# Softmax row sums of a 16-head attention: ScalarE's accumulator or a column of ones in the value matmul

**Trace summary.** How to read it: one execution, slowest core, us unless ns; L and a number is a source line. 1 busy time by engine, 2 the same in 40 slices (tenths; PEclk the granted TensorE clock), 3 DMA queues, 4 the chain that set the end, 5 groups by cost and what they waited for, 6 DMA issues and landing times.

```text
span 416.0 us, 7019 instructions; the slowest of 8 cores (406.1 to 416.0 us)
## 1 busy us (share of the span) xinstructions
PE 340.1 (82%) x2310; PEld 281.7 (68%) x2310; DVE 330.7 (80%) x804; ACT 224.6 (54%) x541; POOL 161.1 (39%) x141
## 2 busy tenths in 40 slices
PE   0300877769999969979679999999999999988996
PEld 0100654547788969866567888888888888675886
DVE  2899698576684854766988999999999989866786
ACT  2183789757634514236535666666655655653642
POOL 1399950000000304225353555445555533430354
PEclk9999999699999969968978999999999999999999
DMA  6699300000000000292121222612222222000001
GB/s 142 223 320 336 77 2 2 1 2 2 0 2 2 1 2 1 65 344 62 40 50 27 50 53 50 239 42 50 53 50 53 51 53 50 2 2 1 0 2 51
DMA packets 10947, 26.54 MB, mean 64 GB/s; under 512 B 2328, under 2 KB 3744, under 8 KB 10272
## 3 DMA queue, kind: packets, MB, share of 16 engines
q1 hardware_dynamic: 10912, 26.10, 21.7%
HBM read 17.71 MB, written 0.52 MB: 44 GB/s over the span
## 4 chain that ended last, share of the span: by engine, by line
PE 54%; DVE 30%; ACT 7%; issue 6%; DMA 2%; DVEq 0%; ACTq 0%
PE bank L1482 10%; PE bank L1546 7%; PE bank L1574 6%; PE bank L1519 5%; PE bank L1591 5%; PE bank L1085 4%; PE bank L1561 4%; PE bank L1113 3%; DVE c_probs L1418 3%; DVE a_nmax L664 3%; PE bank L1904 2%; ACT a_probs L593 2%; DMA xres<-x 2%; DVE ln_rstd L143 1%; DVE a_k_pad L648 1%
## 5 line engine op out<-in xcount | busy, mean ns | idle before, releaser
L1239 POOL TENSOR_TENSOR c_w_lo<-c_w_raw,c_high 128x512 fp32r<-128x512 f32 x32 | 45.7, 1434 | 99.1 <-ACT c_high L1233 99.1
L1276 POOL TENSOR_TENSOR c_turn<-c_raw,cosT 128x512 f32<-128x512 f32 (+2 forms) x34 | 47.0, 1384 | 94.3 <-DVE c_qkT L1393 66.0
L1418 DVE TENSOR_SCALAR c_probs<-c_probs,c_rsum 128x128 f32<-128x128 f32 (+1 forms) x64 | 52.4, 860 | 0.0
L1306 ACT ACTIVATE c_raw<-bank,c_bias 128x512 f32<-128x512 f32 (+2 forms) x34 | 22.5, 663 | 49.9 <-PE bank L1482 49.8
L1482 PE MATMUL bank<-c_xT,c_high 128*128 128x512 f32 (+2 forms) x144 | 46.0, 404 | 2.4 <-ACT c_raw L1306 1.7
L1546 PE MATMUL bank<-c_qkT 128*128 128x256 f32 (+3 forms) x128 | 44.9, 460 | 0.7 <-DVE c_qkT L1393 0.7
L1574 PE MATMUL bank<-c_pT,c_v 128*128 128x512 f32 (+2 forms) x192 | 42.9, 335 | 0.8 <-DVE c_zT L1429 0.5
L593 ACT ACTIVATE a_probs<-bank,a_nmax 128x128 f16<-128x128 f32 (+1 forms) x64 | 33.3, 527 | 14.0 <-DVE a_nmax L664 13.5
L1323 ACT ACTIVATE c_probs<-bank,c_nmax 128x256 f32<-128x256 f32 (+1 forms) x64 | 33.3, 522 | 13.1 <-DVE c_nmax L1406 12.9
L1406 DVE TENSOR_REDUCE c_nmax<-bank 128x1 f32<-128x256 f32 (+1 forms) x64 | 30.7, 483 | 8.2 <-PE bank L1548 8.2
L1423 DVE TENSOR_TENSOR c_pT<-bank,c_pT 128x512 fp32r<-128x512 f32 (+1 forms) x64 | 30.7, 480 | 7.7 <-ACT c_pT L1331 7.5
(11 more groups left out here) (238 smaller groups left out, 929.5 us busy)
## 6 DMA issues: line engine op xcount, KB each, us to landing
c_w_raw<-in_c SPq DMA_DIRECT2D x2, 4096.0 KB, 23.1
c_cross<-c_raw SPq DMA_DIRECT2D x60, 128.0 KB, 2.3
b_gu_raw<-in_b SPq DMA_DIRECT2D x2, 1408.0 KB, 15.5
b_dn_raw<-in_b SPq DMA_DIRECT2D x1, 1664.0 KB, 21.8
d_up_raw<-in_d SPq DMA_DIRECT2D x1, 1024.0 KB, 5.7
d_dn_raw<-in_d SPq DMA_DIRECT2D x1, 1024.0 KB, 7.6
xres<-x SPq DMA_DIRECT2D x1, 512.0 KB, 6.7
out<-xres SPq DMA_DIRECT2D x4, 128.0 KB, 1.8
```

The lines of the kernel that those rows point to most:

```text
L1239: pool.tensor_tensor(head_low(h)[:, cols], head_raw(h)[:, cols], head_high(h)[:, cols].bitcast(F32), ALU.subtract).then_inc(w_lo, 1)
L1276: pool.tensor_tensor(turn[:, j, cols], raw[:, h % 2, j, cols], cosT[:, cols], ALU.mult).then_inc((first_cos if first else qk_cos)[j], 1)
L1418: dve.tensor_scalar(pr, pr, c_rsum[:, h % 2, i:i + 1], None, ALU.mult).then_inc(c_probs_ready[i], 1)
```

**Starting point.**

- time, median of 3 (us): 416.1 (415.6 to 416.87)
- profiled execution: time, span of its slowest core (us): 417.69, 416.0
- spans of the 8 cores (us): 406.1 to 416.0
- PE, DVE, ACT, POOL busy (share of the span): 82%, 80%, 54%, 39%
- 55 to 66 us: PE, DVE, ACT busy (us of 11): 8.50, 10.14, 10.05
- 80 to 123 us: PE, DVE, ACT busy (us of 43): 37.03, 29.92, 25.64
- PE clock granted, 73 to 80 us and 80 to 123 us: 0.56, 0.99

**Computes.**

```python
x = x + attn0(layernorm(x)); x = x + moe0(layernorm(x))
x = x + attn1(layernorm(x)); x = x + moe1(layernorm(x))

# attn0, in f16 with rmsnorm and rope on q and k
logits = einsum('btgrh,bsgh->bgrts', qg, k) * head_scale
logits = where(causal, logits, float32.min)
probs = softmax(logits, axis=-1).astype(float16)
out = einsum('bgrts,bsgh->btgrh', probs, v).reshape(b, s, d)
return out @ wo + bo
```

**Change tried.** The value weights and biases get one more column per group (16 + 1 values). Its weights are zero and GpSimd sets its bias to 1, so that the value matmul of 17 columns also gives the row sum. ACT's exponential loses its accumulator. DVE takes the reciprocals from PSUM. 16 heads x 2 tiles x 17 columns don't fit a PSUM bank of 512, so head 15 goes to columns 478 to 511 of bank 5, which the transposes of odd units use as well, up to column 447; PE waits for DVE's reads of them before unit 17's transposes.

```diff
+VW0 = HD0 + 1
+QKV0 = QK0 + G0 * VW0
+ZW0 = 2 * (H0 - 1) * VW0
...
+    a_z_last = bank[5][:, BANK - 2 * VW0:BANK].rearrange("p (k d) -> p k d", d=VW0)
...
+    def a_z_most(u):
+        return bank[6 + u][:, 0:ZW0].rearrange("p (h k d) -> p k h d", k=2, d=VW0)
...
-        pool.tensor_copy(b16[:], a_b_in[:]).then_inc(b16_ready, 1)
+        chain.step(pool.tensor_copy(b16[:], a_b_in[:]))
+        chain.done()
+        pool.memset(b16[:, QK0:QKV0].rearrange("p (g d) -> p g d", d=VW0)[:, :, HD0:VW0], 1.0).then_inc(b16_ready, 1)
...
-                               a_ps_s(n, k)[:, 0:TRI[2 * u + k]], ACT.Exp, bias=a_nmax[:, n % 2, k:k + 1],
-                               accum_out=a_sums[:, 2 * u + k, h:h + 1]).then_inc(a_probs_ready, 1)
+                               a_ps_s(n, k)[:, 0:TRI[2 * u + k]], ACT.Exp,
+                               bias=a_nmax[:, n % 2, k:k + 1]).then_inc(a_probs_ready, 1)
...
-        dve.wait_ge(a_probs_ready, 2 * H0 * (u + 1))
-        chain.step(dve.reciprocal(a_rsum[:, 2 * u:2 * u + 2, :], a_sums[:, 2 * u:2 * u + 2, :]))
+        dve.wait_ge(a_z_ps, H0 * (u + 1))
+        chain.step(dve.reciprocal(a_rsum[:, :, 0:H0 - 1], a_z_most(u)[:, :, :, HD0]))
+        chain.step(dve.reciprocal(a_rsum[:, :, H0 - 1:H0], a_z_last[:, :, HD0:VW0]))
         chain.done()
-        dve.wait_ge(a_z_ps, H0 * (u + 1))
-        for t in range(2 * u, 2 * u + 2):
-            dve.tensor_tensor(z16[:, t % 2, :].rearrange("p (h d) -> p h d", d=HD0),
-                              a_ps_z[u][:, t % 2, :].rearrange("p (h d) -> p h d", d=HD0),
-                              a_rsum[:, t, :].unsqueeze(2).to_broadcast([P, H0, HD0]), ALU.mult).then_inc(a_z_ready, 1)
+        for k in range(2):
+            z = z16[:, k, :].rearrange("p (h d) -> p h d", d=HD0)
+            dve.tensor_tensor(z[:, 0:H0 - 1, :], a_z_most(u)[:, k, :, 0:HD0],
+                              a_rsum[:, k, 0:H0 - 1].unsqueeze(2).to_broadcast([P, H0 - 1, HD0]), ALU.mult).then_inc(a_z_ready, 1)
+            dve.tensor_scalar(z[:, H0 - 1, :], a_z_last[:, k, 0:HD0], a_rsum[:, k, H0 - 1:H0], None,
+                              ALU.mult).then_inc(a_z_ready, 1)
...
+            if n == H0 + 1:
+                pe.wait_ge(a_z_ready, 4)
...
-                    last = pe.matmul(a_ps_z[u][:, i % 2, h * HD0:(h + 1) * HD0],
+                    last = pe.matmul(a_z_last[:, i % 2, :] if h == H0 - 1 else a_z_most(u)[:, i % 2, h, :],
                                      a_pT[:, n % 2, blocks_of(u).index((j, i)), :],
-                                     qkv[:, j, v0:v0 + HD0], start=(j == 0), stop=(j == i))
+                                     qkv[:, j, v0:v0 + VW0], start=(j == 0), stop=(j == i))
...
-        pe.wait_ge(a_z_ready, 2 * u + 2)
+        pe.wait_ge(a_z_ready, 4 * u + 4)
```

More of the change, by code:

```diff
@@ L42 @@
 QK0 = (H0 + G0) * HD0
-QKV0 = (H0 + 2 * G0) * HD0
+VW0 = HD0 + 1
+QKV0 = QK0 + G0 * VW0
+ZW0 = 2 * (H0 - 1) * VW0
 GW = 32
@@ L388, in preln_stack @@
     a_nmax = sb("a_nmax", [P, 2, 2], F32)
-    a_sums = sb("a_sums", [P, NT, H0], F32)
-    a_rsum = sb("a_rsum", [P, NT, H0], F32)
+    a_rsum = sb("a_rsum", [P, 2, H0], F32)
     a_probs = sb("a_probs", [P, 2, P * UNIT_BLOCKS[1]], F16)
@@ L759, in a_values @@
             u, h = unit_of(n)
-            v0 = QK0 + (h // REP0) * HD0
+            v0 = QK0 + (h // REP0) * VW0
             pe.wait_ge(a_pT_ready, n + 1)
@@ L2037, with room @@
     biases = np.stack([bias_halves(g["b_Q"]), bias_halves(g["b_K"]), g["b_V"].T], axis=1)
+    def room(v):
+        v = v.reshape(-1, G0, HD0)
+        return np.concatenate([v, np.zeros((v.shape[0], G0, 1), v.dtype)], axis=2).reshape(-1, G0 * VW0)
     groups = {
-        "a": [chunks(np.concatenate([a["wq"], a["wk"], a["wv"]], axis=1)), np.concatenate([a["bq"], a["bk"], a["bv"]])[None],
+        "a": [chunks(np.concatenate([a["wq"], a["wk"], room(a["wv"])], axis=1)),
+              np.concatenate([a["bq"][None], a["bk"][None], room(a["bv"])], axis=1),
               chunks(a["wo"]), a["bo"][None], np.stack([tiles(cs0), tiles(sn0)], axis=2),
```

**Estimate beforehand.** The prediction saw the first attention bound by a ring of PE, DVE and ACT steps, no engine full for long. Gain 2.6 us minus cost 1.6 us gave 1.0 us less, 415.1 us, range 412.9 to 417.3.

**Outcome.** Run time went down by 0.63%.

The kernel before takes 416.61 us and the changed one 413.66 us (medians of 7 runs each); the ratio is 0.9937, with a 95% interval of 0.9913 to 0.9961, or 2.6 us less (1.6 to 3.6). The forecast was 415.1 us. The profiled executions took 417.69 us before and 413.66 us after. A few disturbed executions of the later experiments took 429 to 445 us; the ratios leave them out.

A forecast was written before the change was run, and what follows sets the result against it.

The forecast's parts named there:

- the ring: First attention: heads move through PE scores, DVE maximum, ACT exponential and PE transposes, with no engine full for long.
- A read costs 0.09 us, not its 0.19 us of busy time: Accumulator read after each first-attention exponential: starts before the exponential ends, so removing it saves about 0.09 us.
- Gain of 2.6 us from the reads, 0.7 in the first sixteen heads and 1.9 in the second: First attention: one read per two heads in the ring, 8 x 0.09 us; then up to both reads per unit.
- two thirds of 2.9 us: Second sixteen heads, ScalarE also copying: 16 x 0.18 = 2.9 us if all reads counted; 1.9 us taken.
- Division in the first half 0.9 us: VectorE after the last value matmul: two small reciprocals of 0.25 us and two more multiplies of 0.2 us.
- Division in the second half 0.5 us: VectorE's later reciprocals and extra multiplies in the second half: perhaps 0.5 us, as PE has expert matmuls ahead.
- one more wait and memset ahead of them push its end by about 0.2 us: Kernel start: an added wait and memset before GpSimd's clears end a held VectorE operation about 0.2 us later, a cost.
- the tiny VectorE operation of 4.46 us: Kernel start: VectorE operation under way all through GpSimd's clears, its end expected to move about 0.2 us later.
- The sum: Whole kernel: gain 2.6 us minus cost 1.6 us gives 1.0 us less.
- The way to a slower kernel: Only 1.0 us of reads on the path, PE's wait and VectorE tails costing 2.5 us: 417.6 us; slower chance 0.20.
- both VectorE tails: VectorE's longer divisions closing the two attention halves, forecast at 0.9 us and perhaps 0.5 us.
- The stages behind: Stages after the first attention: shifted as they stand.

**Why the prediction was right in direction and range, and where it missed.**

**The main cause.** ScalarE's accumulator reads were on the ring of the first attention. With the reads put back into the changed kernel its loop over the 32 units took 64.8 instead of 62.45 us and the time went to 1.0007 of the kernel before; with the reads taken from the kernel before its loop went from 64.2 to 61.65 us and the time to 0.9917. With the stretch behind the loop they are worth 2.6 to 2.75 us. The new division takes 0.8 to 1.0 us of it back, and a shorter hold of VectorE by GpSimd at the start, which the prediction did not have, gives 0.6 to 1.5 us.

**A read costs 0.09 us, not its 0.19 us of busy time: right.** The read starts before its exponential has ended. Two heads of the first half take 1.80 us where they took 1.88 with one read on the ring, and a unit beside the experts 3.47 us where it took 3.66 with two.

**Gain of 2.6 us from the reads, 0.7 in the first sixteen heads and 1.9 in the second: right in the sum, by two misses that cancel.** Measured were 2.6 and 2.75 us, but by the starts of the row maxima 1.0 to 1.3 us of it came up to unit 17, and 1.3 us behind it with 0.2 us in the stretch behind the loop. In the second sixteen heads both reads of a unit counted, 0.18 us per unit, only in the last units, from 28 on; the prediction took two thirds of 2.9 us, and it was about half. That the two errors cancel is luck.

**Division in the first half 0.9 us: too high.** Its two sizes, 0.25 us for a reciprocal and 0.2 us for a multiply, were estimates without a row. Before, VectorE went from the first multiply to the next maxima in 0.68 us, now from the first reciprocal in 1.32 us, 0.64 us more: 0.40 us for both reciprocals and 0.24 us more for the multiplies. The row maxima behind it came 0.6 us later. **Division in the second half 0.5 us: too high.** The changed kernel against the kernel before with only the reads taken out puts the new division at 0.8 us in the loop, 0.6 of them the first half's, and 0.2 us behind it, 1.0 us in all against the forecast 1.4; with the reads in both kernels it is 0.8 us. PE's new wait of 0.72 us ahead of unit 17's transposes cost nothing beside this, as far as the traces show: it ended while VectorE was at its queued maxima.

**The start, "one more wait and memset ahead of them push its end by about 0.2 us": wrong, in its sign.** This is the step that failed. The prediction read the tiny VectorE operation of 4.46 us as one that lasts until GpSimd's clears end, whatever is ahead of them. It lasted so because cast and clears were issued back to back: over three profiles with that order six of nine such operations that began during the cast lasted over 4 us, and over three with a wait between cast and clears all five ended with the cast, after 0.23 to 0.43 us. The wait and the small memset put into the kernel before alone made it 1.5 us faster (ratio 0.9965, 0.9948 to 0.9982). Over the same three profiles with the wait, 24 cores, the stretch from the first layernorm statistics to the end of the normalise took 7.95 us on average and 9.4 at most; over the three without it 8.6 and 9.9. The average is 0.7 us lower. With the wait no single VectorE operation there took over 2.5 us, though in one core two in a row added up to 4.1 us. The three cores with an operation of over 4 us in the kernel before, 1, 2 and 4, were its three longest, 413.3, 416.0 and 413.8 us. The metric is the slowest core, so what strikes a few cores counts; but a hold of 4 us cost such a core only 1 to 2.5 us against most others, whose normalise was held by the same clears. With the clears moved ahead of the bias, where they meet neither, the stretch took 5.95 us at most and the kernel before went to 0.9932 by itself.

**The sum.** Attention 2.6 to 2.75 less 0.8 to 1.0 gives 1.8 us, which the loop shows directly (64.2 to 62.45), where 1.2 was forecast; the start gives 0.6 us (the changed kernel against the same with the ones in the loaded bias, so that cast and clears follow back to back again; by the ratios, whose intervals overlap) to 1.5 us (the wait and the memset alone), where a cost of 0.2 was forecast. Together 2.4 to 3.3 us less, against 2.6 us measured (1.6 to 3.6) and 1.0 forecast. The traces, with 0.7 us at the end of the normalise, favour the lower end; where within 0.6 to 1.5 us the start's share lies stays open. Of the 1.6 us by which the forecast gain fell short, the division is 0.4 to 0.6, the start 0.8 or more and the reads 0.15 at most.

**The way to a slower kernel**, only 1.0 us of the reads on the path and both VectorE tails paid in full, did not come: the reads were worth 2.6 to 2.75 us and the tails 0.8 to 1.0. **The stages behind** were to shift as they stand, and did: from the second half's residual sum to the last exponential of the second attention 245.4 and 245.3 us, means that in the other runs lay between 245.0 and 246.9.

The VectorE operation that was held waited out the rest of a cast and three clears, 4.4 us in core 4 of the kernel before. The Trainium skill, in "SBUF — State Buffer", section "SBUF: two separate sides", says that VectorE and GpSimd share one port pair as an exclusive lock, that the one that starts second waits for the whole instruction of the other, and that a VectorE operation with two SBUF inputs wants the pair only against a GpSimd operation that reads SBUF. The kind of operation agrees: in core 3 of the kernel before, VectorE operations of two inputs ran in 0.16 us each during a clear of 1.80 us, which reads nothing, and one took 0.35 us beside the cast; every operation of that kernel's layernorm that took over 0.6 us was a TENSOR_SCALAR. The length does not: by the page's rule alone an estimate for core 4 is the rest of the cast, 7.75 - 7.36 = 0.4 us, or one clear of 1.80 us. Here the measurement decides.

**What to carry to other kernels.**

Cost an accumulator read by how much later the exponential's consumer starts, not by its own duration, and count how many lie on the ring per unit. When a sum comes out right, look whether its parts did. On several cores, read the slowest core's first microseconds beside the others', up to the point where the stage ends and not only to the longest instruction: a stall that strikes a few cores can set the time of all, and what it costs is how much later they leave the stage. The cure can be a gap, or an earlier place for GpSimd's clears, while it waits for a load.

**What the hardware showed unexpectedly.**

A VectorE TENSOR_SCALAR of 128x4 elements (0.17 us alone) that starts during a GpSimd cast of 0.50 us, with clears queued behind it without a gap, lasted 4.16, 4.45 and 4.37 us in three cores, to 0.03 or 0.04 us after the last clear. It is not always the last clear: in two more kernels with cast and clears back to back six others began during the cast, of which three lasted until the last clear (4.32 to 4.46 us), two until the second (2.64 and 2.68) and one until the cast's end (0.35). With GpSimd waiting for its cast all five that began during it, in three kernels, ended within 0.03 us of the cast's end (0.23 to 0.43 us), but a next one was then held up to 2.33 us by the clears. The normalise of four tiles, also TENSOR_SCALAR, took 1.38 us alone and 4.23 us beside the clears. Timeline of the kernel before, core 3:

```profile
8.27 0.52 POOL L523 CAST a_b<-a_b_in 128x384 f16<-128x384 f32 x1 [6.73 <-DMA a_b_in<-in_a]
8.45 0.35 DVE L153 SCALAR_TENSOR_TENSOR ln_rstd<-ln_sq,ln_rstd 128x4 f32<-128x4 f32 x1
8.73 1.80 POOL L524 MEMSET a_q_pad<- 128x2048 f16 x1
8.83 0.16 DVE L149 TENSOR_TENSOR ln_sq<-ln_rstd 128x4 f32<-128x4 f32 x1
...
9.43 4.23 DVE L185 TENSOR_SCALAR a_xn<-xres,ln_mv,ln_rstd 128x256 f16<-128x256 f32 x4
```

An operation of two inputs is held by the cast (0.35 us, to the cast's end) and not by the clear (0.16 us).
